# A mixer and expert layer on one core: the order of the set-up work, and the signals of the late weight pieces

**Profiler page.** The page is one execution under the profiler, slowest core; times in us unless marked ns, Lnnn a source line. Parts: engine busy times, 40 slices in busy tenths (PEclk is TensorE's granted clock), DMA queues, the critical chain, the costliest instruction groups (busy, mean ns, idle before and its releaser), DMA issues.

```text
span 674.7 us, 11003 instructions
## 1 busy us (share of the span) xinstructions
PE 608.3 (90%) x3500; PEld 431.0 (64%) x3500; DVE 448.2 (66%) x761; ACT 394.6 (58%) x532; POOL 437.4 (65%) x371
## 2 busy tenths in 40 slices
PE   3887999999998999999998999999999998898966
PEld 1664566856686566855686566855686566665735
DVE  6895985299625985299625984299627974378535
ACT  4875655667475655667466656667477645634212
POOL 7267899369961899369961899269963897113401
PEclk9998999999998999999999999999999999999959
DMA  8320201020100201020100101020101005600001
GB/s 276 93 63 3 74 3 42 0 74 5 42 1 5 74 3 42 0 74 4 41 2 10 69 3 42 0 75 4 42 1 34 2 3 117 136 5 1 1 0 63
DMA packets 13704, 25.81 MB, mean 38 GB/s; under 512 B 6276, under 2 KB 9732, under 8 KB 13264
## 3 DMA queue, kind: packets, MB, share of 16 engines
q1 hardware_dynamic: 13360, 23.77, 12.6%
q10 hardware_dynamic: 288, 1.31, 0.5%
HBM read 22.21 MB, written 2.03 MB: 36 GB/s over the span
## 4 chain that ended last, share of the span: by engine, by line
PE 30%; POOL 29%; issue 27%; DVE 9%; ACT 2%; DMA 1%; POOLq 1%; SPq 0%; DVEq 0%; ACTq 0%
PE proj L470 9%; POOL y_all L1452 9%; POOL conv L1425 8%; PE misc L561 7%; POOL w_lo L1439 4%; PE lmat L470 4%; POOL sq_half L1460 4%; DVE conv L1033 2%; PE proj L593 2%; POOL rstd L1468 1%; DMA conv<-xT 1%; POOL wo_nw L1414 1%; PE yps L532 1%; DVE mix_all L1062 1%; PE yps L550 1%
## 5 line engine op out<-in xcount | busy, mean ns | idle before, releaser
L1425 POOL TENSOR_TENSOR conv<-conv,shifted 128x506 f32<-128x506 f32 x96 | 157.2, 1641 | 112.6 <-DVE conv L1033 112.4
L1062 DVE TENSOR_TENSOR mix_all<-mix_all,score 128x768 f32<-128x768 f32 x112 | 117.1, 1046 | 59.1 <-ACT mix_all L890 58.9
L470 PE MATMUL proj<-x_hi,w_hi 128*128 128x512 f32 x264 | 117.3, 444 | 13.3 <-DVE conv L1033 9.7
L890 ACT ACTIVATE mix_all<-lmat 128x768 f32<-128x768 f32 x112 | 90.3, 806 | 42.8 <-PE lmat L513 42.7
L1033 DVE SCALAR_TENSOR_TENSOR conv<-proj,taps,conv 128x510 f32<-128x510 f32 (+1 forms) x152 | 112.8, 743 | 2.7
L561 PE MATMUL misc<-wo_nw,y_all 128*128 128x256 f32 x448 | 104.4, 383 | 3.9 <-DVE score L1053 3.9
L470 PE MATMUL proj<-x_hi,w_lo 128*128 128x512 f32 x264 | 104.8, 397 | 0.0
L470 PE MATMUL proj<-x_lo,w_hi 128*128 128x512 f32 x264 | 104.1, 394 | 0.0
L1452 POOL TENSOR_TENSOR y_all<-y_all,gate 128x256 f32<-128x256 f32 x112 | 99.4, 895 | 0.0
L846 ACT ACTIVATE conv<-proj,taps 128x512 f32<-128x512 f32 x76 | 58.9, 775 | 68.7 <-PE proj L470 68.7
L561 PEld LDWEIGHTS misc<-wo_nw,y_all 128*128 128x128 f32 x448 | 83.4, 190 | 20.7 <-DVE score L1053 7.1
(11 more groups left out here) (209 smaller groups left out, 974.8 us busy)
## 6 DMA issues: line engine op xcount, KB each, us to landing
w_raw<-w_in SPq DMA_DIRECT2D x14, 640.0 KB, 4.5
wo_raw<-w_out SPq DMA_DIRECT2D x8, 512.0 KB, 4.2
conv<-w_v SPq DMA_DIRECT2D x4, 512.0 KB, 8.4
w_raw<-w_o SPq DMA_DIRECT2D x4, 512.0 KB, 15.8
w_raw<-w_in ACTq DMA_DIRECT2D x2, 640.0 KB, 7.3
conv<-xT SPq DMA_DIRECT2D x2, 512.0 KB, 7.6
acc<-x_rows SPq DMA_DIRECT2D x1, 1024.0 KB, 7.3
cs_l<-cs_l_dram SPq DMA_DIRECT2D x64, 9.0 KB
```

The source lines that it names most:

```text
L470: mm = pe.matmul(unit_bank(n, u), lhsT=w[:, j, k, :], rhs=x[:, k, half * HALF:(half + 1) * HALF], start=(i == 0), stop=(i == len(parts) - 1))
L890: act.activation(mix_all[:, q % MIXES, :], pair, ACT.Exp, scale=-1.0).then_inc(exp_done, 1)
L1062: dve.tensor_tensor(mix[q % MIXES][:, :, :, :], mix[q % MIXES][:, :, :, :], score[b % 2][:, :].rearrange("p (c l) -> p c l", c=3).unsqueez ...
L1425: pool.tensor_tensor(dst, dst, src, ALU.add).then_inc(conv_done, 1)
```

**Starting point.**

| what | value |
|---|---|
| median of 3 runs | 678.36 us (675.91 to 681.91) |
| the profiled execution's own time | 676.43 us |
| span of the profiled execution | 674.7 us |
| TensorE (PE) matmul busy | 608.3 us, 90% of the span |
| GpSimd (POOL) busy | 437.4 us, 65% |
| VectorE (DVE) busy | 448.2 us, 66% |
| ScalarE (ACT) busy | 394.6 us, 58% |
| mean granted clock of TensorE | 0.983 of full speed |

**Task.**

```python
proj = jnp.einsum('bld,pd->blp', hidden_states, W_in)
gate = proj[..., :INTER]; hbc = proj[..., INTER:INTER + CONV_DIM]; dt = proj[..., INTER + CONV_DIM:]
xc = lax.conv_general_dilated(...)              # 4 taps along the tokens, each channel by itself
hbc = jax.nn.silu(xc + conv_b)                  # gives x, Bm (B) and Cm (C)
dt = jax.nn.softplus(dt + dt_bias)
Abar = dt * A                                   # A = -exp(A_log)
A_cs = jnp.cumsum(Abar, -1)                     # the decays
Lmat = jnp.exp(_segsum(Abar))                   # exp of differences of the decays, causal
scores = jnp.einsum('bclhn,bcshn->bhcls', C_c, B_c)
Y_diag = jnp.einsum('bhcls,bcshp->bclhp', scores * Lmat, xdt)   # xdt = x * dt
...
g = y * jax.nn.silu(gate); gg = g * lax.rsqrt(mean of g*g + EPS)
out = jnp.einsum('bli,di->bld', gg * norm_weight, W_out)
```

**Change tried.** Five edits. In the set-up VectorE does the taps of units 0 to 3, then all pieces of the decay chain, then the taps of units 4 to 11; the copies for the expert layer (`sig`, `small`) and of `dt_tok` go behind the taps of unit 10, where the decay chain and three small steps stood before. ScalarE and TensorE take the units and gates of group 0 in another order (`FIRST_ACT`). For group 0 the first decay difference stands ahead of the first scores, behind the taps of unit 11. The three pieces of the late weight split signal one by one (two on a new semaphore, `w_lo_piece`, the last on `w_lo_done`), and the units of groups 1 to 7 wait for the piece that holds their tile, where unit 10 waited for all three.

```diff
--- before.py
+++ after.py
@@ -67,6 +67,7 @@
 ]
 Y_BUF = [0, 1, 2, 0]
 LATE_TILES = {13: (5, 7), 14: (7, 9), 15: (9, 10)}
+LATE_PIECES = len(LATE_TILES) - 1
 MIXES = 3
 BEHIND = 2
 SPLIT_T = 5
@@ -97,13 +98,14 @@
 
 
 
-SQ_STEPS, MAX_STEPS, DT_STEPS, SIM_STEPS, CS_STEPS = 3, 4, 5, 8, 24
+SQ_STEPS, MAX_STEPS, DT_STEPS, CS_STEPS, SIM_STEPS = 3, 4, 5, 21, 24
+TAPS_AHEAD = 4
 
 V_SEQ, V_NORM, V_EXP, V_ROUTE = 2, 3, 17, 21
 PIECES = 3 + 2 * NPART
-FIRST_ACT = [("u", 0), ("u", 1), ("u", 2), ("u", 3), ("g", 0), ("g", 1), ("u", 4), ("s", 0), ("u", 5), ("g", 2),
-             ("u", 6), ("s", 1), ("g", 3), ("u", 7), ("g", 4), ("u", 8), ("s", 2), ("u", 9), ("g", 5), ("u", 10),
-             ("s", 3), ("g", 6), ("u", 11), ("g", 7), ("s", 4), ("s", 5)]
+FIRST_ACT = [("u", 0), ("u", 1), ("u", 2), ("u", 3), ("g", 0), ("g", 1), ("u", 4), ("g", 2), ("u", 5), ("g", 3),
+             ("u", 6), ("s", 0), ("u", 7), ("s", 1), ("g", 4), ("g", 5), ("g", 6), ("g", 7), ("u", 8), ("u", 9), ("s", 2),
+             ("u", 10), ("s", 3), ("u", 11), ("s", 4), ("s", 5)]
 FIRST_UNITS = [CONV_U + i if what == "g" else i for what, i in FIRST_ACT if what != "s"]
 CONSTS = 12
 
@@ -229,6 +231,7 @@
         x_lo_done = sem("x_lo_done")
         w_hi_done = sem("w_hi_done")
         w_lo_done = sem("w_lo_done")
+        w_lo_piece = sem("w_lo_piece")
         dt_ps = sem("dt_ps")
         a_step = sem("a_step")
         v_step = sem("v_step")
@@ -446,8 +449,15 @@
                     pe.wait_ge(w_lo_done, 2 * n + 1)
                     if first:
                         pe.wait_ge(x_lo_done, KT)
-                if u == (CONV_U if first else 2 * SPLIT_T):
-                    pe.wait_ge(w_lo_done, 2 * n + 2)
+                if first and u == CONV_U:
+                    pe.wait_ge(w_lo_done, 2)
+                elif not first:
+                    for i, (lo, hi) in enumerate(LATE_TILES.values()):
+                        if u == (2 * lo if lo == SPLIT_T else CONV_U + lo - CONV_T):
+                            if hi == NT:
+                                pe.wait_ge(w_lo_done, 2 * n + 2)
+                            else:
+                                pe.wait_ge(w_lo_piece, LATE_PIECES * n - LATE_PIECES + 1 + i)
 
                 if u < CONV_U and first:
                     if u >= 4:
@@ -632,10 +642,14 @@
 
                 turn(g, k, 0, 0)
                 turn(g, k, 0, 1)
-                if not (isinstance(g, int) and g == 0):
+                if isinstance(g, int) and g == 0:
+                    pe.wait_ge(mid_taps, CONV_U)
+                    differences(g, 0)
+                    scores(g, k, 0)
+                else:
                     unit(g, UNITS - 1)
-                scores(g, k, 0)
-                differences(g, 0)
+                    scores(g, k, 0)
+                    differences(g, 0)
 
             def beside(g, k, what, i):
 
@@ -1243,11 +1257,6 @@
             dve.wait_ge(a_step, 5)
             chain(dve.tensor_tensor(dt_T, dt_T, sp_abs, ALU.add))
             assert steps[0] == DT_STEPS
-            chain(dve.tensor_scalar(sig[:, :], sig[:, :], 1.0, None, ALU.add))
-            chain(dve.reciprocal(sig[:, :], sig[:, :]))
-            dve.wait_ge(dt_ps, 2)
-            chain(dve.tensor_copy(small[:, 20, :], yps[1][0:BATCH, 0:EXPERTS]))
-            assert steps[0] == SIM_STEPS
             cs1v = cs1.rearrange("h (b c l) -> h b c l", b=2, c=2)
             restv = rest.rearrange("h (b c l) -> h b c l", b=2, c=2)
             cs2v = cs2.rearrange("h (b l) -> h b l", b=2)
@@ -1282,16 +1291,22 @@
                             counted(dve.tensor_tensor(restv, a, own, ALU.subtract))
                             counted(dve.tensor_tensor(rest2v, a2, across, ALU.subtract))
 
-            for u in range(CONV_U):
+            for u in range(TAPS_AHEAD):
                 taps(0, 0, u)
-                for i in (2 * u, 2 * u + 1):
-                    if i < PIECES:
-                        cs_piece(i)
-                if 2 * u == PIECES + 1:
-                    assert steps[0] == CS_STEPS, steps[0]
+            for i in range(PIECES):
+                cs_piece(i)
+            assert steps[0] == CS_STEPS, steps[0]
+            for u in range(TAPS_AHEAD, CONV_U):
+                taps(0, 0, u)
+                if u == CONV_U - 2:
                     dve.wait_ge(dt_ps, 3)
                     counted(dve.tensor_copy(dt_tok[:, :, :].rearrange("p (s t) h -> p t s h", s=2),
                                             yps[0][:, :].rearrange("p (t s h) -> p t s h", t=NTT // 2, s=2)))
+                    counted(dve.tensor_scalar(sig[:, :], sig[:, :], 1.0, None, ALU.add))
+                    counted(dve.tensor_copy(small[:, 20, :], yps[1][0:BATCH, 0:EXPERTS]))
+            assert steps[0] == SIM_STEPS, steps[0]
+            dve.wait_ge(v_step, steps[0])
+            chain(dve.reciprocal(sig[:, :], sig[:, :]))
             dve.wait_ge(v_step, steps[0])
             dve.wait_ge(consts, CONSTS)
             open_group(0)
@@ -1440,8 +1455,7 @@
                                          w_raw[:, lo * KT * P:hi * KT * P],
                                          w_hi[:, lo:hi, :, :].rearrange("p t k c -> p (t k c)").bitcast(F32),
                                          ALU.subtract)
-                if hi == NT:
-                    ins.then_inc(w_lo_done, 1)
+                ins.then_inc(w_lo_done if hi == NT else w_lo_piece, 1)
 
             def gate_pair(g, r):
 
```

**Outcome.** Run time went down by 1.1%.

| what | before | after |
|---|---|---|
| median of 7 runs each | 678.67 us | 671.59 us |
| ratio of the times, 95% interval | 1 | 0.9894 (0.9865 to 0.9923) |
| own time of the profiled execution | 676.43 us | 668.91 us |
| its span | 674.7 us | 667.1 us |
| mean granted clock of TensorE | 0.983 | 0.977 |

The kernel became 1.1% faster, 7.1 us by the medians and 7.6 us by the spans of the two profiled executions. The profiled execution of after is the fastest of its seven (668.91 to 673.36 us).

The account below looks back on a forecast made before the run. The prediction took TensorE as the bound at the end of each group's pairs. Seven transitions at 1.2 us (8.4 us) plus 1 us from the set-up gave 9.4 us, so about 669 us, range 664 to 673.5.

Parts of the forecast that it names:

- The main cause: End of each group's pairs: TensorE's 1.66 us wait ahead of unit 10 for the last late piece goes, in seven transitions.
- The new wait behind it: TensorE's sums of squares: GpSimd delivers their input at 109.89 us, TensorE arrives at 109.49 us, so about 0.4 us comes back.
- 1.2 us per transition: Transitions of groups 0 to 6: 1.2 us of the 1.66 us wait is kept in each, 7 x 1.2 = 8.4 us.
- 1 us from the set-up: Set-up: the last taps, before at 48.65 us, and the first group each start about 1 us earlier.
- the later units would starve VectorE a little: Set-up, units 8 to 11: standing behind all gates, they let ScalarE and TensorE starve VectorE a little; no separate size given.
- the end of the decay chain: Set-up on VectorE: the decay chain, which ended at 38.63 us, should end about 3 us earlier.
- The wait of 1.53 us: Set-up: VectorE no longer waits 1.53 us for the similarity sums.
- The first decay difference, moved ahead of the scores: Group 0: moving the difference ahead of the scores saves nothing, since the exponential still stands behind the silu.
- the clock fall: Set-up, opposite case: units 8 to 11 held back, first group some 10 us later, TensorE's clock falls in that gap; 681 us.

**Why the prediction was nearly right.**

**The main cause.** TensorE waited 1.66 us at the end of each group's pairs for three pieces of the low weight that GpSimd makes, of which its next unit reads only the first; with one signal for each piece that wait is gone in all seven transitions from one group to the next. With these signals alone, and the set-up as before, the kernel took 671.88 us against 677.8 us (ratio 0.9918, 0.9889 to 0.9946), and with the new set-up but without these signals 679.51 us (ratio 1.0023, 0.9994 to 1.0051).

**The new wait behind it, forecast right.** The prediction read from GpSimd's rows that the sums of squares would not come earlier, and so would hold TensorE 0.4 us later on. The trace shows 0.35 us idle there, ended by GpSimd's sum, and 2.6 us in seven. With the third piece moved behind the sums on GpSimd this wait vanished: at the sums 1.70 us were kept in place of 1.20 us, six transitions became 0.31 to 0.36 us shorter and the last 0.69 us.

**The term that was mis-sized: 1.2 us per transition.** The prediction expected 1.2 us of the 1.66 us to be kept in each transition. Where TensorE starts the sums of squares exactly that was kept: 111.15 - 99.25 = 11.90 us from the first piece before, 110.06 - 99.36 = 10.70 us after. Over the whole transition, which ends where GpSimd starts to scale the output weights, it is 1.06 us (27.00 against 25.94 us), in seven 7.33 us and not 8.4 us. Of the missing 0.14 us, 0.10 us lies in the four small matmuls of the sums: behind idle time the next group starts 0.47 us after them (110.06 to 110.53 us), without it 0.37 us (111.15 to 111.52 us); the other six transitions show 0.44 to 0.47 us and 0.36 us. The prediction took only the idle time itself for the price of a wait, not the start behind it.

**The term that failed: 1 us from the set-up.** The prediction expected the last taps and the first group 1 us earlier, and no more, since the decays did not hold the first group and the later units would starve VectorE a little. That reason was the right one. The decays did not hold the first group, and units 8 to 11, placed behind all gates, left VectorE without work for 3.04 and 0.58 us. But the prediction took the loss for smaller than it was, and it left out that three small copies (0.68, 0.87 and 0.17 us) now stand between the taps of unit 10 and those of unit 11, on the path. The oldest tap of unit 11 was made at 46.81 + 0.70 = 47.51 us by ScalarE's row, so by an estimate from these rows its taps could have started some 0.8 us before 48.30 us. So the last taps came 0.35 us earlier and GpSimd's weight split behind them 0.38 us earlier. At the first of the three weight pieces for the next group, some 45 us on, even that was gone (99.36 against 99.25 us). With units 8 to 11 ahead of or between the gates the split came 3.70 us earlier still, which shows that the order, and not the decay chain, held the end of the set-up. It does not show a gain of that size: that execution's span was only 0.3 us shorter than after the change, because it lost 2.16 us in each of two later stretches in which TensorE's clock fell to 0.50.

**A step that came out larger and was worth nothing: the end of the decay chain.** Forecast about 3 us earlier, it came 5.6 us earlier (33.02 against 38.63 us). The wait of 1.53 us was gone, the taps of four units stood ahead of its end in place of five, and its two long subtractions took 0.68 us in place of 1.79 us, as GpSimd, which had run beside them, was now idle. No wait of the first group hung on it. The first decay difference, moved ahead of the scores, was forecast to save nothing: ScalarE's 0.25 us of idle time behind it is gone, but no gain in the whole time can be seen from it.

**The sum.** 8.4 + 1 = 9.4 us was forecast. The two profiled executions give 7.33 us from the transitions and 0.27 us from all else, 7.6 us, and the medians give 7.1 us (678.67 and 671.59 us). That all else came to so little is partly chance, as the clock fell at different places in the two executions. By the medians, the signals alone gave 5.9 us.

What stays open is where the 0.38 us between the set-up and that first piece went. TensorE's granted clock was low there in both traces, but in different places, and no single wait accounts for the difference. The prediction had the clock fall only if the first group started some 10 us later; it started no later, and still the clock was at 0.50 from 50 to 58 us, where before it was full until 58 us. Every kernel with the new set-up shows a lower mean clock: 0.972 after the change and 0.973 with the new set-up alone (medians), against 0.981 before and 0.978 with the new signals alone. So the clock is a likely cause of the loss, but no run separates it. Nor can one trace of each settle 0.38 us: from the weight split behind the set-up to that first piece it was 45.41 us before, and with the same set-up and the new signals 44.61 us; it was 45.90 us after the change, and with the same set-up and the old signals 47.40 us.

**What to carry to other kernels.**

A wait for the last of several pieces is worth splitting when the first consumer reads only the first piece: compare the end of that piece with the moment when the waiting engine became free. Before summing the gain, go down the waiting engine's list to the next thing that another engine delivers and subtract; here 1.66 us became 1.2 us by that alone, and 1.06 us with the restart. Moving a chain forward in the set-up gains nothing if the units behind it are queued behind work that nobody waits for yet. Look also at what a new order does to TensorE's clock: here it fell earlier behind a longer stretch with little work, and that this cost back what the order saved is likely, but not shown.

**What the runs showed of the hardware.**

A subtraction of VectorE with both inputs in SBUF took longer while GpSimd worked beside it. In the set-up of before, the subtraction of the decay chain ran beside an addition of GpSimd, and took 1.79 us:

```profile
29.86 1.79 DVE L1282 TENSOR_TENSOR conv<-conv,y_all 128x512 f32<-128x512 f32 x1
```

```profile
29.82 1.28 POOL L1425 TENSOR_TENSOR conv<-conv,shifted 128x506 f32<-128x506 f32 x1 [2.00 <-DVE conv L1033]
```

After the change GpSimd was idle from 26.6 to 34.5 us, and the same subtraction took 0.68 us. The taps, whose one input lies in PSUM, take 0.74 us on average in both kernels. The small addition to `sig` (4 by 32, one input in SBUF) was slower too: 0.87 us beside an addition of GpSimd, 0.17 us before without one. The Trainium skill, GPSIMD Engine Reference, Key points, says that GpSimd "shares its SBUF interfaces with VectorE", with contention for instructions that have two SBUF inputs or run in a 2-port mode; the trace agrees, with 1.79 against 0.68 us.

TensorE's clock fell to its lower level in the set-up. The stretches of 4 us from 48 us on, after the change (columns: stretch, length, then busy time and count of TensorE, its weight loads, VectorE, ScalarE and GpSimd, the granted clock of TensorE, DMA share, GB/s), and then one stretch of before:

```profile
48.00:52.00 4.00, 0.82 (x2) 0.13 (x2) 3.31 (x7) 1.29 (x2) 1.50 (x2) 0.66 0.00 0
52.00:56.00 4.00, 2.50 (x8) 1.92 (x8) 1.02 (x2) 3.48 (x4) 2.54 (x1) 0.50 0.01 2
56.00:60.00 4.00, 3.51 (x11) 2.39 (x12) 1.17 (x1) 0.55 (x1) 4.00 (x3) 0.56 0.00 0
60.00:64.00 4.00, 4.00 (x27) 2.50 (x27) 3.01 (x5) 3.55 (x6) 4.00 (x1) 1.00 0.00 0
```

```profile
52.00:56.00 4.00, 1.69 (x10) 1.26 (x10) 0.56 (x1) 3.74 (x4) 2.16 (x1) 1.00 0.01 2
```

After the change TensorE's last unit of the set-up ends at 44.48 us (48.58 us before). It has almost nothing to do from 48 to 52 us (0.82 us busy), and the clock is at 0.50 of full speed, 1.2 GHz, in the next stretch; five of the six matmuls of the first unit of group 1 then take 0.63 us each, where they took mostly 0.39 us before. Before the change the clock was still full in that stretch and fell later, from 56 to 64 us (0.78 and 0.79). The Trainium skill, TensorE: Matmul & The Clock Gate, What's actually happening, states that the clock has just these two levels and depends on how busy the engine has been; the trace agrees, with 0.50 in one stretch and 1.00 two stretches later.
